# A fused transformer kernel: normalization and most of a router moved beside the preparation of the first queries

## The chip, the cores and the metric

The kernel runs on one core of a Trainium2 chip. The metric is the time of one execution on the device, in microseconds (us); lower is better. Three runs of the kernel before gave 1553.31, 1564.46 and 1556.97 us; their median, 1556.97 us, is the time that the forecast stands against. Engines: PE is TensorE, DVE is VectorE, ACT is ScalarE, POOL is GpSimd, SP is the engine that issues most of the DMAs.

## The reference

Eight sequences of 512 tokens with 128 channels pass six blocks, each with a layer normalization in front and an addition to `x` behind:

```
x = x + 0.5 * L0_ffn(layernorm(x))     # mixture of experts
x = x + L0_attn(layernorm(x))          # 16 heads, latent attention, causal
x = x + 0.5 * L0_ffn(layernorm(x))     # the same experts again
x = x + 0.5 * L1_ffn(layernorm(x))     # channel mixing with the token before
x = x + L1_attn(layernorm(x))          # 16 heads, chunk mask
x = x + 0.5 * L1_ffn(layernorm(x))
```

The mixture of experts is what the change is about. A router of three layers (128 to 512, 512 to 512, 512 to 8, the first two with bias and relu) gives eight logits to each token; softmax, the best two of eight, each expert takes at most 80 tokens of a sequence, two layers per expert, and the outputs are added up with the gates as weights ("combining").

## The kernel before

Everything is in float32 but the attention scores, whose queries and keys are split into three bfloat16 parts. Sequences go in pairs: pair `m` of the experts has sequences `s` = 0 and 1. Attention goes by instances `a` (one sequence, one layer), each with 16 heads, 256 heads in all. For each pair the steps are:

- `stats`, `apply`, `turn`: layer normalization. DVE takes the statistics (L957 to L962), POOL the inverse root (L759), DVE applies it (L972), PE transposes the result (L1170), ACT copies it out (L817). The name is ("stats", d, l, i): d = 0 and 1 are the buffers of the experts' sequences, d = 2 that of the attention.
- `h1` (four matmuls of 128x512), `h2` (four steps of four such matmuls), `lg`, `lgt`: the router up to its logits. ACT takes h1 and h2 out (L832). The router of pair 1, sequence 1, keeps h1 in the same buffer that holds the matrix of the combining of pair 0, sequence 1, so it can start only behind that.
- `exp`, `find`, `mark`, `weights`, `pos`: softmax, choice, places. `send` (POOL, an indirect DMA of rows into DRAM), `fetch` (SP, the sorted rows back), `xd` (transposes).
- `f1`, `f2`, `dt`, `eo`, `comb`: the experts, the matrix of the combining, and the combining, 20 matmuls of 128x128; DVE adds its result to x (L1070).
- `q`, `v`, `k`: the projections of an attention instance. ACT and DVE take q and k out (L878, L1078), POOL splits them (L772, L774); `spread` stores the parts to DRAM (SP), `rep` loads them back laid out for eight heads (SP, six DMAs of 192 KB each time).

What sets the order: every engine walks through one list, `plan`, and issues its share of each step in that list's order; nothing is reordered. The list begins with `prologue`, all of pair 0 and the first queries. Then come head steps n = -8 to 260, three parts each. In head step n PE computes the scores of head n+8 by query, whose row maxima DVE takes (L1124), and, from n = 0 on, the scores of head n by key, whose exponentials ACT takes (L903) and POOL masks (L797). Weighing of values comes four heads later. The function `lay` deals the other steps over the parts of a stretch of head steps: it starts a new part at each NEXT, and also when a part holds more than `each`; `each` is the smallest share with which all steps fit into the stretch.

All PE work that is not attention goes through two PSUM banks in turn: a step waits until the step two before it has been taken out of its bank. Score matmuls have banks of their own.

```python
def norm(d, l, i):
    return [("stats", d, l, i), NEXT, NEXT, ("apply", d, l, i), NEXT, NEXT, ("turn", d, l), NEXT]
def prepare(a):
    return norm(PAIR, a, batch_of(a)) + [("q", a), ("v", a), ("k", a), ("spread", a), NEXT, ("rep", a, 0)]
def second(m):
    return [("fetch", m, 0)] + interleave([NEXT, NEXT] + arrived(m, 0), experts_norm(m, 1) + router(m, 1))
```

`interleave` shuffles two lists evenly. `arrived` are the two `xd` steps, `ahead(m)` the sends of sequence 1 of pair m beside the normalization and router of sequence 0 of pair m+1. In the prologue NEXT means nothing.

Of the kernel before, what the change touches and what calls it, by code (L numbers as in the profile page):

```python
# [63 lines left out]
def macaron(nc, x, dq, uq, dkv, uk, uv, wo0, rw1, rb1, rw2, rb2, rw3, rb3, ew1, eb1, ew2, eb2,  # L64
            wq, bq, wk, bk, wv, bv, wo, bo, att_scale, w_r, w_k, w_v, mu_r, mu_k, out):
    ctx = ExitStack()
    with ctx:
# [372 lines left out]
        def batch_of(a):  # L440

            return PAIR * BLOCKS[a // PAIR][1] + a % PAIR
# [14 lines left out]
        def interleave(a, b):  # L457

            places = [((i + 0.5) / len(v), j, step) for j, v in enumerate((a, b)) for i, step in enumerate(v)]
            return [step for _, _, step in sorted(places)]  # L460
# [15 lines left out]
        def norm(d, l, i):  # L476
            return [("stats", d, l, i), NEXT, NEXT, ("apply", d, l, i), NEXT, NEXT, ("turn", d, l), NEXT]

        def router(m, s):
            return ([("h1", m, s, c) for c in range(NC)] + [NEXT, NEXT] + [("h2", m, s, c) for c in range(NC)]  # L480
                    + [NEXT, NEXT, ("lg", m, s), NEXT, ("lgt", m, s), NEXT, ("exp", m, s), ("find", m, s), NEXT, ("mark", m, s), NEXT,
                       ("weights", m, s), ("pos", m, s), NEXT])
# [7 lines left out]
        def dispatch(m, s):  # L490
            steps = []
            for k in range(TOPK):
                for t in range(0, NT, 2):
                    steps += [("send", m, s, k, t), ("send", m, s, k, t + 1), NEXT]
            return steps

        def experts_norm(m, s):
            return norm(s, EXPERTS_LN[s][m], PAIR * EXPERTS_PAIR[m] + s)

        def experts(m):  # L500
            steps = [("f1", m, 0, 0), ("f1", m, 0, 1)]
            for e in range(E):
                if e + 1 < E:
                    steps += [("f1", m, e + 1, 0), ("f1", m, e + 1, 1)]
                steps.append(("f2", m, e))
                if e % 4 < 3:
                    steps += [("dt", m, e // 4, c) for c in ((4, 3), (2, 1), (0,))[e % 4]]
                if m + 1 < len(EXPERTS_PAIR):
                    steps.append(("send", m + 1, 0, e // NT, e % NT))
            return steps + [NEXT] + [("eo", m, j) for j in range(3)] + [NEXT]  # L510

        def arrived(m, s):
            return [("xd", m, s, 0), ("xd", m, s, 1)]

        def combine(m, s):
            return [("comb", m, s), NEXT]
# [5 lines left out]
        def prepare(a):  # L522
            return norm(PAIR, a, batch_of(a)) + [("q", a), ("v", a), ("k", a), ("spread", a), NEXT, ("rep", a, 0)]
# [9 lines left out]
        def lay(first, last, steps):  # L533

            count = NB * (last + 1 - first)

            def places(each):
                at, held, found = 0, 0, []
                for step in steps:
                    if step == NEXT or held >= each:  # L540
                        at, held = at + 1, 0
                    if step != NEXT:
                        found.append((at, step))
                        held += SHARE.get(step[0], 0)
                return found

            each = 1
            while places(each)[-1][0] >= count and each < MOST:
                each += 1
            for at, step in places(each):  # L550
                at = min(at, count - 1)
                ticks[first + at // NB, at % NB].append(step)
# [5 lines left out]
        def needed(a):  # L558

            return NH * a - LEAD  # L560
# [4 lines left out]
        def second(m):  # L565

            return [("fetch", m, 0)] + interleave([NEXT, NEXT] + arrived(m, 0), experts_norm(m, 1) + router(m, 1))

        def ahead(m):

            sent = dispatch(m, 1) + [("fetch", m, 1)]
            if m + 1 < len(EXPERTS_PAIR):
                sent = interleave(sent + [NEXT, NEXT], experts_norm(m + 1, 0) + router(m + 1, 0))
            else:
                sent += 6 * [NEXT]
            return sent + arrived(m, 1)

        prologue = (experts_norm(0, 0) + interleave(router(0, 0), experts_norm(0, 1))
                    + interleave(dispatch(0, 0) + [("fetch", 0, 0)], router(0, 1)) + arrived(0, 0)
                    + ahead(0) + experts(0) + combine(0, 0) + prepare(0) + combine(0, 1) + [("rep", 0, 1)])  # L580
        MARGIN = 6
        assert NH * 2 - LEAD - MARGIN >= NH - UNIT + TAKE_AT
        lay(FIRST + 4, FIRST + 4 + 4, prepare(1))
        lay(FIRST, needed(2) - MARGIN - 1,
            second(1) + ahead(1) + experts(1) + combine(1, 0) + combine(1, 1))

        MIXED = (3, 5, 6, 7)
        for k, m in enumerate((2, 3, 4, 5, 6, 7), 1):
# [820 lines left out]
```

## Time and profile before

| | |
|---|---|
| median of three runs | 1556.97 us |
| the profiled execution, its own time | 1561.93 us |
| its span, first to last instruction | 1560.2 us |
| PE busy | 1326.6 us, 85% |
| DVE busy | 931.0 us, 60% |
| mean granted clock of TensorE | 0.924 |
| first scores of head 0 (PE) | 191.76 us |
| first row maximum of head 0 (step -8) | 192.5 us |
| first row maximum of head 8 (step 0) | 238.5 us |
| first row maximum of head 24 (step 16) | 328.7 us |

### The profile page before, as it was taken

What the parts mean: (1) busy time and instruction counts of PE and PEld (TensorE: products, weight loads), DVE (VectorE), ACT (ScalarE), POOL (GpSimd) and SP (SyncE); (2) the same over time, 40 slices, a digit from 0 to 9 for tenths busy, and PEclk for the clock granted to TensorE, in tenths of its full rate; (3) what the DMA queues carried; (4) which work ended last, traced back from release to release, by engine and by line L of the source; (5) the groups of instructions that cost most, each with busy time, mean ns of one, the idle gap of its engine ahead of it and who ended that gap; (6) DMA issues with size and microseconds to landing.
All of it is one profiled execution on the core that took longest, in us unless ns stands there. A gap on an engine that the chain in (4) does not pass through costs nothing.

```text
span 1560.2 us, 25567 instructions
## 1 busy us (share of the span) xinstructions
PE 1326.6 (85%) x8280; PEld 752.5 (48%) x8280; DVE 931.0 (60%) x3688; ACT 711.2 (46%) x1491; POOL 559.7 (36%) x1287
## 2 busy tenths in 40 slices
PE   1878488999999999889999999799998798887885
PEld 1336334654466447544574457443664365433442
DVE  6113254765577547665667556844767477786772
ACT  1222124554455445454455444554546364554553
POOL 1121113442344245343444334333544333334331
PEclk9988788999999999999999999999999999998888
DMA  7000201112020202021121102020211102022000
GB/s 222 17 25 7 73 28 46 47 31 65 14 87 12 82 9 77 20 63 34 35 66 61 34 13 87 11 82 5 64 36 45 52 21 73 19 79 74 23 16 14
DMA packets 49194, 72.97 MB, mean 47 GB/s; under 512 B 7113, under 2 KB 40796, under 8 KB 44454
## 3 DMA queue, kind: packets, MB, share of 16 engines
q1 hardware_dynamic: 41398, 61.72, 13.2%
q10 hardware_dynamic: 3568, 6.22, 1.3%
q0 software_dynamic: 4096, 3.40, 0.8%
q8 instruction: 67, 1.10, 0.3%
q14 instruction: 65, 0.53, 0.1%
HBM read 51.76 MB, written 24.36 MB: 49 GB/s over the span
## 4 chain that ended last, share of the span: by engine, by line
PE 63%; DVE 20%; issue 5%; DMA 3%; ACT 3%; POOL 3%; SPq 1%; POOLq 0%; DVEq 0%; ACTq 0%
PE ps L1158 58%; DVE ps L1124 7%; DVE xn L972 2%; PE ps L1170 2%; DVE stats L957 2%; DMA krep<-k_out 2%; PE ps L1359 1%; DVE dispt L1087 1%; PE ps L1348 1%; DVE mv L960 1%; DVE qmax L1124 1%; POOL sent L766 1%; DMA k_out<-kparts 1%; DVE x L1098 1%; DVE dispt L1095 1%
## 5 line engine op out<-in xcount | busy, mean ns | idle before, releaser
L1124 DVE CUSTOM_DVE_ANT_0 ps<-ps,mask 128x512 f32<-128x512 f32 (+3 forms) x1024 | 487.8, 510 | 316.9 <-PE ps L1158 313.7
L903 ACT ACTIVATE prob<-ps 128x384 f32<-128x384 f32 (+1 forms) x768 | 396.0, 525 | 385.9 <-PE ps L1158 381.8
L797 POOL TENSOR_SCALAR_AFFINE_SELECT prob<-prob 128x128 f32<-128x128 f32 (+1 forms) x768 | 268.9, 355 | 619.9 <-ACT prob L903 615.6
L1158 PE MATMUL ps<-krep,qrep 96*128 96x512 bf16 (+3 forms) x1024 | 284.4, 320 | 101.4 <-DVE qmax L1124 75.5
L1158 PE MATMUL ps<-qrep,krep 99*128 99x512 bf16 (+3 forms) x1024 | 280.2, 316 | 3.8 <-ACT prob L903 3.1
L1158 PEld LDWEIGHTS ps<-krep,qrep 96*128 96x128 bf16 x1024 | 96.1, 100 | 347.6 <-DVE qmax L1124 207.4
L1158 PE MATMUL ps<-dispt,rw_sb 128*128 128x512 f32 x480 | 215.9, 594 | 1.6 <-ACT dispt L832 1.6
L1158 PE MATMUL ps<-prob,vaug 128*9 128x512 f32 (+3 forms) x2048 | 182.3, 453 | 0.6 <-POOL prob L797 0.6
L766 POOL DMA_INDIRECT sent<-xn,to_row x128 | 127.5, 996 | 92.5 <-DVE to_row L1025 51.1
L1124 DVE DVE_READ_ACCUMULATOR2_ANT qmax<- 128x1 f32 x1024 | 144.0, 141 | 0.0
L1158 PEld LDWEIGHTS ps<-dispt,rw_sb 128*128 128x128 f32 x480 | 89.3, 190 | 96.7 <-issue 91.1
L832 ACT ACTIVATE work<-ps,bias 128x512 f32<-128x512 f32 x60 | 41.2, 687 | 164.9 <-PE ps L1158 164.9
L759 POOL TENSOR_TENSOR rstd<-veps,half 128x4 f32<-128x4 f32 x48 | 49.0, 1020 | 172.4 <-DVE veps L962 172.4
L1158 PEld LDWEIGHTS ps<-qrep,krep 99*128 99x128 bf16 x1024 | 92.9, 102 | 32.5 <-ACT prob L903 14.2
L1158 PE MATMUL ps<-xd,ew_sb 128*128 128x160 f32 x512 | 95.3, 323 | 3.1 <-DVE xt L1078 2.0
L1158 PEld LDWEIGHTS ps<-xd,ew_sb 128*128 128x128 f32 x512 | 81.9, 204 | 11.5 <-DVE xt L1078 2.8
L1158 PE MATMUL ps<-hx,ew_sb 128*128 128x160 f32 x512 | 82.8, 305 | 1.9 <-ACT hx L852 0.8
L1158 PE MATMUL ps<-xt,rw_sb 128*128 128x512 f32 x128 | 78.7, 715 | 1.8 <-ACT xt L817 1.6
L1158 PEld LDWEIGHTS ps<-hx,ew_sb 128*128 128x128 f32 x512 | 74.3, 192 | 11.8 <-issue 6.8
L1158 PEld LDWEIGHTS ps<-hx,dispt 128*128 128x128 f32 x640 | 74.0, 193 | 4.6 <-ACT hx L867 1.9
L1158 PE MATMUL ps<-hx,dispt 128*128 128x128 f32 x640 | 74.6, 276 | 1.5 <-ACT hx L870 1.5
L1158 PEld LDWEIGHTS ps<-prob,vaug 128*9 128x9 f32 x2048 | 37.8, 90 | 60.8 <-issue 35.3
(163 smaller groups left out, 1499.2 us busy)
## 6 DMA issues: line engine op xcount, KB each, us to landing
qrep<-q_out SPq DMA_DIRECT2D x96, 192.0 KB
krep<-k_out SPq DMA_DIRECT2D x96, 192.0 KB
q_out<-qparts SPq DMA_DIRECT2D x16, 384.0 KB, 2.5
k_out<-kparts SPq DMA_DIRECT2D x16, 384.0 KB, 2.5
dispt<-sent SPq DMA_DIRECT2D x16, 342.5 KB, 3.2
ew_sb<-L_ffn_eW ACTq DMA_DIRECT2D x1, 2048.0 KB, 13.0
x<-L_attn_x SPq DMA_DIRECT2D x8, 256.0 KB, 4.9
sent<-xn,to_row POOLq DMA_INDIRECT x128
```

The source lines that it names most:

```text
L759: pool.tensor_tensor(rstd[d][:, :], veps[d][:, :], half[:, :], ALU.pow).then_inc(ln_rstd[d], 1)
L766: pool.indirect_dma_start(out=sent[s], out_offset=bass.IndirectOffsetOnAxis(ap=to_row[s][:, k, t:t + 1], axis=0), in_=rows[s][:, t, :], in ...
L797: pool.affine_select(out=v, in_=v, compare_op=ALU.is_ge, fill=0.0, base=0, pattern=blocks_of + [[1, P]], channel_multiplier=-1).then_inc(c ...
L832: act.activation(dst(m, s)[:, c, :], bank(room(name, m, s, c)), ACT.Relu, bias=bias[:, col + c:col + c + 1]).then_inc(taken[nth[name, m, s ...
L903: act.activation(prob[:, k % PRING, PROB_AT[b]:PROB_TO[b]], bank(B0 + score_bank(k, b), 0, width(b)), ACT.Exp).then_inc(ex, 1)
L957: ins = dve.bn_stats(stats[d][:, t, :], xs[i][:, t, :])
L960: ins = dve.bn_aggr(mv[d][:, t, :], stats[d][:, t, :])
L972: ins = dve.tensor_scalar(xn[d][:, t, :], xs[i][:, t, :], mv[d][:, t, 0:1], rstd[d][:, t:t + 1], ALU.subtract, ALU.mult)
L1087: dve.scalar_tensor_tensor(dst, xdiff[s], bias[:, col:col + 1], xt[s][:, 0:T], ALU.mult, ALU.add).then_inc(mix[s], 1)
L1124: ins = dve.tensor_tensor_reduce(out=v, in0=v, in1=mask[:, T - size:T], scale=1.0, scalar=LOWEST, op0=ALU.add, op1=ALU.max, accum_out=qmax ...
L1158: return pe.matmul(o, left, right, start=start, stop=stop, skip_group_check=True)
L1170: ins = pe.transpose(bank(b, to * P, (to + 1) * P), src[:, t, :], ident[:, :])
```

## The change

Both combinings of pair 0 now stand one behind the other ahead of `prepare(0)`. The preparation of the first queries is interleaved with the first part of `second(1)`: the fetch of sequence 0 of pair 1, the normalization of sequence 1 of pair 1, and its router up to `h2` number 2 of 0 to 3 (the last two of these steps behind `prepare(0)`). The rest of `second(1)` and all that follows is dealt over the same stretch of head steps, -8 to 17, as before.

```diff
+        BEHIND = second(1).index(("h2", 1, 1, 2)) + 1
         prologue = (experts_norm(0, 0) + interleave(router(0, 0), experts_norm(0, 1))
                     + interleave(dispatch(0, 0) + [("fetch", 0, 0)], router(0, 1)) + arrived(0, 0)
-                    + ahead(0) + experts(0) + combine(0, 0) + prepare(0) + combine(0, 1) + [("rep", 0, 1)])
+                    + ahead(0) + experts(0) + combine(0, 0) + combine(0, 1)
+                    + interleave(prepare(0), second(1)[:BEHIND - 2]) + second(1)[BEHIND - 2:BEHIND] + [("rep", 0, 1)])
...
         lay(FIRST, needed(2) - MARGIN - 1,
-            second(1) + ahead(1) + experts(1) + combine(1, 0) + combine(1, 1))
+            second(1)[BEHIND:] + ahead(1) + experts(1) + combine(1, 0) + combine(1, 1))
```

The change adds two lines, so later line numbers are two higher.

PE from the last transposes of the experts' outputs to the first scores, before (`hx,dispt` is a combining, `ident,xn` a `turn`, `xt,aq`, `av,xt` and `xt,ak` are q, v and k):

```order
L1258 MATMUL ps<-ident,xd 128x128 x10
L1158 MATMUL ps<-hx,dispt 128x128 x20
L1170 MATMUL ps<-ident,xn 128x128 x4
L1158 MATMUL ps<-xt,aq 128x512
L1158 MATMUL ps<-av,xt 128x128 x4
L1158 MATMUL ps<-xt,ak 128x512
L1158 MATMUL ps<-hx,dispt 128x128 x20
```

The same place on PE after the change (`xt,rw_sb` is h1, `dispt,rw_sb` is h2, four matmuls a step):

```order
L1260 MATMUL ps<-ident,xd 128x128 x10
L1160 MATMUL ps<-hx,dispt 128x128 x40
L1172 MATMUL ps<-ident,xn 128x128 x8
L1160 MATMUL ps<-xt,rw_sb 128x512
L1160 MATMUL ps<-xt,aq 128x512
L1160 MATMUL ps<-xt,rw_sb 128x512
L1160 MATMUL ps<-av,xt 128x128 x4
L1160 MATMUL ps<-xt,rw_sb 128x512
L1160 MATMUL ps<-xt,ak 128x512
L1160 MATMUL ps<-xt,rw_sb 128x512
L1160 MATMUL ps<-dispt,rw_sb 128x512 x12
```

The second combining moved ahead of the first turn, one h1 stands ahead of each of q, v and k and one behind, and three h2 stand behind them.

DVE around the combinings, before, up to the first row maximum (`x<-x,ps` adds a combining):

```order
L1062 TENSOR_SCALAR xd<-ps,bias 128x2x80
L1070 TENSOR_TENSOR x<-x,ps 128x512
L957 BN_STATS stats<-x 128x6 x4
L960 BN_AGGR mv<-stats 128x2 x4
L962 TENSOR_SCALAR veps<-mv 128x4
L972 TENSOR_SCALAR xn<-x,mv,rstd 128x128 x4
L1078 SCALAR_TENSOR_TENSOR xn<-ps,zcol,qparts 128x512
L1078 SCALAR_TENSOR_TENSOR xt<-ps,zcol,kparts 128x512
L1070 TENSOR_TENSOR x<-x,ps 128x512
L1124 ISA ps,qmax<-ps,mask 128x512
```

The same on DVE after the change:

```order
L1064 TENSOR_SCALAR xd<-ps,bias 128x2x80
L1072 TENSOR_TENSOR x<-x,ps 128x512 x2
L959 BN_STATS stats<-x 128x6 x4
L962 BN_AGGR mv<-stats 128x2 x4
L964 TENSOR_SCALAR veps<-mv 128x4
L959 BN_STATS stats<-x 128x6 x4
L962 BN_AGGR mv<-stats 128x2 x4
L964 TENSOR_SCALAR veps<-mv 128x4
L974 TENSOR_SCALAR xn<-x,mv,rstd 128x128 x8
L1080 SCALAR_TENSOR_TENSOR xn<-ps,zcol,qparts 128x512
L1080 SCALAR_TENSOR_TENSOR xt<-ps,zcol,kparts 128x512
L1126 ISA ps,qmax<-ps,mask 128x512
```

Both additions, and the second normalization's statistics, now stand ahead of the first `apply`.

PE in the first head steps, before (`krep,qrep` are scores by query, four a head):

```order
L1158 MATMUL ps<-krep,qrep 128x512
L1158 MATMUL ps<-krep,qrep 128x256
L1158 MATMUL ps<-krep,qrep 128x128
L1158 MATMUL ps<-krep,qrep 128x384
L1158 MATMUL ps<-krep,qrep 128x512
L1158 MATMUL ps<-krep,qrep 128x256
L1158 MATMUL ps<-krep,qrep 128x128
L1158 MATMUL ps<-krep,qrep 128x384
L1170 MATMUL ps<-ident,xn 128x128 x4
L1158 MATMUL ps<-krep,qrep 128x512
L1158 MATMUL ps<-xt,rw_sb 128x512
```

PE in the first head steps after the change (`ident,dispt` is xd, `work,rw_sb` lg, `fold,work` lgt):

```order
L1160 MATMUL ps<-krep,qrep 128x512
L1160 MATMUL ps<-dispt,rw_sb 128x512 x4
L1160 MATMUL ps<-krep,qrep 128x256
L1160 MATMUL ps<-krep,qrep 128x128
L1160 MATMUL ps<-krep,qrep 128x384
L1232 MATMUL ps<-ident,dispt 128x128 x4
L1160 MATMUL ps<-krep,qrep 128x512
L1160 MATMUL ps<-work,rw_sb 32x512 x4
L1160 MATMUL ps<-krep,qrep 128x256
L1160 MATMUL ps<-krep,qrep 128x128
L1160 MATMUL ps<-fold,work 128x8 x4
```

The router's last h2 and its logits stand where the normalization stood, and what followed in steps -3 to 15 moved up by four to five steps.

## Rows read from the trace of the kernel before

**Rows 1.** The page, chain that ended last, shares by engine.
```profile
PE 63%; DVE 20%; issue 5%; DMA 3%; ACT 3%; POOL 3%; SPq 1%; POOLq 0%; DVEq 0%; ACTq 0%
```

**Rows 2.** The chain before head 0: start us, us, what.
```profile
159.22 4.72 PE ps L1158 x40
...
163.96 0.70 DVE x L1070
...
164.68 0.88 DVE stats L957 x4
...
166.25 1.05 POOL rstd L759
...
167.33 1.12 DVE xn L972 x4
...
168.50 0.67 PE ps L1170 x4
...
169.85 5.73 PE ps L1158 x12
...
175.60 0.70 ACT kparts L878
...
176.32 0.76 DVE xt L1078
...
185.06 6.66 DMA krep<-k_out
```

**Rows 3.** Stretches between first combining and head 2.
```profile
core 0: us, PE busy (x) PEld busy (x) DVE busy (x) ACT busy (x) POOL busy (x), PEclk, DMA share, GB/s
...
163.90:168.50 4.60, 0.02 (x1) 0.00 (x1) 3.22 (x14) 0.00 (x0) 1.04 (x1) 1.00 0.00 0
168.50:175.60 7.10, 6.41 (x18) 3.96 (x19) 0.75 (x1) 1.88 (x4) 1.76 (x2) 0.54 0.01 2
175.60:180.30 4.70, 4.66 (x40) 4.47 (x39) 0.76 (x2) 0.69 (x1) 1.77 (x2) 0.97 0.33 112
180.30:191.70 11.40, 0.00 (x0) 0.00 (x0) 0.69 (x1) 0.00 (x0) 0.00 (x0) 0.61 0.48 146
191.70:203.20 11.50, 7.80 (x19) 3.17 (x20) 7.65 (x35) 1.29 (x2) 1.01 (x1) 0.50 0.39 113
```

**Rows 4.** PE in time, head steps -6 to 1: start us, us, instructions.
```profile
203.60 1.02 PE L1158 MATMUL ps<-xt,rw_sb 128*128 128x512 f32 x2
...
244.70 2.07 PE L1158 MATMUL ps<-xt,rw_sb 128*128 128x512 f32 x2
```

**Rows 5.** Stretches of head steps, columns as in Rows 3.
```profile
192.50:238.50 46.00, 34.40 (x128) 15.49 (x126) 27.57 (x130) 10.92 (x19) 6.65 (x11) 0.83 0.15 45
207.10:218.50 11.40, 11.40 (x33) 4.99 (x33) 4.44 (x24) 2.05 (x4) 1.84 (x5) 1.00 0.00 0
260.10:328.70 68.60, 66.58 (x485) 45.98 (x484) 40.73 (x164) 32.33 (x74) 25.27 (x56) 0.95 0.10 28
331.00:333.10 2.10, 2.10 (x25) 0.90 (x23) 1.89 (x9) 1.54 (x4) 0.98 (x3) 1.00 0.06 14
366.60:372.90 6.30, 6.30 (x32) 2.54 (x30) 2.48 (x12) 2.75 (x6) 0.99 (x3) 1.00 0.39 125
372.90:387.00 14.10, 11.05 (x82) 5.30 (x82) 11.98 (x67) 5.90 (x14) 4.84 (x11) 0.78 0.02 7
333.10:337.60 4.50, 2.78 (x21) 0.89 (x20) 4.43 (x24) 3.21 (x7) 2.54 (x6) 1.00 0.31 78
397.70:409.80 12.10, 12.10 (x38) 5.75 (x37) 2.64 (x13) 4.06 (x9) 4.08 (x10) 1.00 0.03 9
192.50:328.70 136.20, 120.78 (x676) 70.78 (x675) 77.58 (x331) 53.35 (x111) 43.19 (x92) 0.89 0.13 38
```

## The prediction

> **What bounds the kernel now.** The shares of the chain of work that ended last come first: PE carries 63% of it [rows 1], so work taken from PE counts in full only where PE is what the chain runs through. The change touches the stretch from the first combining (159.2 us) to head step 16 (328.7 us), and nothing stands in another order from step 18 on. So I read the chain through that stretch in order of time, then the stretches of it with each engine's busy time.
>
> Two stages follow each other. From 159.2 to 191.8 us one thread of work leads from the first combining over the normalization, q, k, POOL's split, the store and the load to the first scores [rows 2]. PE is idle in it twice: 4.6 us under the normalization and 11.4 us under the stores and loads [rows 3]. In the head stage it depends on the step: in the stretch of three h2 PE is busy in all of the 11.4 us, while over steps -8 to -1 together it is busy in 34.4 of 46.0 us [rows 5]; DVE's maxima and chains through several engines hold the others. The clock falls with the idle time: behind the 4.6 us gap the granted clock is 0.54, then 0.97 while the combining runs, 0.61 and 0.50 in and behind the 11.4 us gap [rows 3]. An h1 takes 2.07 us in a slow stretch and 1.02 us in a fast one [rows 4]; I use 2.0 and 1.0.
>
> **The change, part one: the first scores come later.** Before, the second combining ran under POOL's split of the keys and cost nothing. Now:
> - DVE adds both combinings before it takes statistics, and PE needs 4.72 us for the second [rows 2]: +4.7 us, all on the thread.
> - The second statistics stand in front of the first `apply` on DVE. They take 1.5 us (164.68 to about 166.2), and POOL's root (1.05 us and its hand-overs) runs beside them [rows 2]: +0.4 us.
> - h1 number 0 stands ahead of q and needs the second normalization: its `apply` 1.12 us behind the first, a turn of 0.67, a copy of about 0.6. Before, q started 1.35 us after the turn's start [rows 2]; now h1 starts about 2.5 us after it: +1.15 us.
> - h1 number 0 itself. The idle time ahead of it (4.6 us before, about 5 us now) has the same shape, so I expect the slow clock again: +2.0 us (1.0 at the fast one).
> - From the start of q to the end of k: 5.73 us before [rows 2]. Now v stands in q's bank and must wait until ACT and DVE have taken q, which takes 0.70 + 0.76, some 1.5 us, by the same step of k [rows 2]; h1 number 1 runs in that wait. With q still slow and the others fast: 2.0 + 1.5 + 1.0 (v) + 1.0 (h1) + 1.0 (k) = 6.5: +0.8 us.
>
> Sum +9.0 us. All fast it would be 4.7 + 0.4 + 1.15 + 1.0 - 0.2 = 7.0; slow until the end of k, with five steps of 2.0 in the last term, 4.7 + 0.4 + 1.15 + 2.0 + 4.3 = 12.5. From the end of k (175.6) to the first scores (191.8) it is 16.2 us of ACT, DVE, POOL and DMAs [rows 2], which the change leaves alone: the fetch on SP moves ahead of `spread`, but waits only for sends that are long done and for the first combining. So the first scores move from 191.8 to about 200.8.
>
> Behind k, PE runs an h1 (1.0), waits for k's bank (0.6 more) and runs three h2. Three of them with the score matmuls between took 11.4 us [rows 5]; without some 0.9 of scores, 10.5, or 3.5 each. In all 12.1 of the 16.2 us: hidden, with 4.1 us idle left. That cover is the point of the change, and if the h2 ran slow it would be gone (third rival).
>
> **Part two: what the head stage loses.** Steps -8 to 15 took 136.2 us [rows 5]. They lose a normalization, four h1 and three h2; the rest is dealt over the same steps, so everything moves up by four to five steps. I price the new steps by rows in which the same sequence stands.
> - Step -8, last h2 and an xd: step 24, with the same two, took 6.3 us [rows 5], of which about 1.0 was scores by key that step -8 lacks. The clock at that point is open (below): 5.3 fast, 9 slow; I take 7.
> - Steps -7 to -5, logits to sends and an `apply`: steps 25 to 27 took 14.1, DVE busy in 11.98 [rows 5]; I take 13, between.
> - Step -4, statistics, apply, turn: 4.5, as step 18 [rows 5].
> - Step -3, three h1, a turn and q: a bare step is 2.1 [rows 5], less 0.9, with 4.3 of added work: 5.5, and up to 8.5 slow behind those DVE-bound steps; 6.5.
> - Step -2, v, h1, k: 4.5 in the same way, with waits.
> - Step -1, three h2: 12.1 in step 31 [rows 5], less 0.9 for scores by key: 11.2.
>
> Sum 46.7, so 47, with 43.5 and 51 as ends, against 46.0 before: the run-up is no shorter, but has done more. Steps 0 to 15 then hold what steps 4 to 15 held, 68.6 us, less one h2 (3.5), plus four bare steps of 2.1 [rows 5]: 73.5, and 1 us for the start-up that step 0 always has: 74.5, with 72.5 and 77 as ends. Together 121.5 (116 to 128) against 136.2: -14.7 us (-8 to -20). Of this 10.5 is the three h2, which stood where PE never idled.
>
> **Sum:** +9.0 - 14.7 = -5.7 us; ends -13 and +4.5. The profiled execution took 1561.93 us, 5 us above the median of the runs and inside their spread; the change in it is the same length, so I put it on the median: 1556.97 - 5.7, about 1551 us. The runs spread by 11 us, so less than 1% (15.6 us) can't be told from no change.
>
> **Rivals.** *First, the run-up pays nothing back (1555).* If normalization and h1 in steps -7 to -5 lay in time that DVE and its waits held anyway (PE was idle in 11.6 of 46.0 us there [rows 5]), only the three h2 come off: +9.0 - 10.5 = -1.5. For it: h1 steps stand beside maxima. Against: with h1 at 2.0 in the slow stretch [rows 3, 4], PE was the later one there.
>
> *Second, the filled gap keeps the clock up (1547).* Before, PE stood idle for 11.4 us and the first 11.5 us of heads ran at 0.50 [rows 3]. Now 4.1 us remain idle. If the clock holds through them, step -8 costs 5.3 instead of 7, and the h1 of step -3 may be quick too: 3 to 4 us more gain, -9.5. The Trainium skill, "TensorE: Matmul & The Clock Gate", section "HAM oscillation", asks for just this, to leave no long idle gaps on PE since each makes the next matmuls start slow. Against it: the 4.6 us gap was enough to bring 0.54 behind it [rows 3], and 4.1 is close to that.
>
> *Third, slower (1562): the clock stays low through the prologue.* Then k ends 12.5 us late, at 188.1, and the h1 (2.0) and three h2 (7 each) run to about 211, past the landing of the keys at 204; the scores stand behind them in PE's queue. The first scores are 19.5 us late, the gain stays 14.7: +4.8. It decides where an h2 takes more than (16.2 - 1.6) / 3 = 4.9 us. Against it: before, the clock was back at 0.97 some 7 us after PE's restart, with q, v and k alone as work [rows 3].
>
> That the steps don't move as described I leave out: the listed orders of PE and DVE show them moved. The DMAs also stay as they were, but for one fetch.
>
> **How the numbers follow.** Forecast 0.50 (1551, by itself 1546 to 1557); first rival 0.22, second 0.18, third 0.10. The ends of the sum, -13 and +4.5, give 1544 and 1561.5; the range 1543 to 1562 holds the forecast, the second rival, the first, and about half of the third. Over 1% faster needs more than the best end together with luck of the runs: 0.04. Over 1% slower needs the third rival and half of the gain lost: 0.03. Within 1%: 0.93.
>
> **What would show it.** In the profile of the changed kernel: the first scores of head 0 near 201 us (198.8 to 204); q starting about 9 us after the second combining ends; three h2 in one piece at about 3.5 us each that end some 4 us ahead of the first scores; first row maximum of head 8 near 248.5 and of head 24 near 323 us, and from step 18 on the same step times. I am wrong if the h2 run at 7 us, if the first scores come later than 204, or if steps 0 to 15 take over 77 us, which would mean that something other than PE holds them.

## The result and the profile after

The changed kernel took 1546.93 us (median of 11 runs, 1543.32 to 1552.1) against 1557.53 us before (11 runs): ratio 0.9931, interval [0.9913, 0.995], some 10.6 us faster. The forecast was 1551 us, 5.7 us faster; the measured time lies inside the range that was given, 1543 to 1562, but the gain is nearly twice the forecast one. Run again on another occasion beside the kernel before (`e10_changed_again`), it gave 0.9933.

The profiled execution of the changed kernel took 1545.28 us, its span 1543.5. That is 16.7 us less than the profiled one of before, of which 10.2 us lie in the stretch that the change touches: from the start of the first combining to head step 16 it was 169.5 us (159.22 to 328.7), and is 159.3 (156.53 to 315.8). The other 6.5 us lie ahead of the first combining (2.7) and behind step 16 (3.8), where no instruction moved; over the medians they are not there, so I take them for the spread between executions. Of the 10.2, up to 2.5 us may be of that kind too: one step ran slow in the profiled execution of before (shown below). Below, times are counted from the start of the first combining where two kernels are compared.

The chain of the changed kernel through the stretch, in order of time (start us, us, what), answers to [rows 2]:

```profile
156.53 9.18 PE ps L1160 x80
...
165.80 0.70 DVE x L1072
...
166.53 0.88 DVE stats L959 x4
...
169.48 1.04 POOL rstd L761
...
170.55 1.13 DVE xn L974 x4
...
171.72 1.13 PE ps L1172 x4
...
173.53 8.74 PE ps L1160 x18
...
182.29 0.70 ACT kparts L880
...
191.75 6.51 DMA krep<-k_out
...
198.31 6.64 PE ps L1160 x11
```

Both combinings run in one piece (9.18 us), the addition on the chain is now the second one (165.80, 9.3 us after the start instead of 4.7), and from the first h1 to the end of k it is 8.74 us. The first scores stand 41.8 us after the start of the first combining, against 32.5 before; in `e10_changed_again`, the same kernel once more, it is 41.2.

Stretches of the changed kernel, columns as in [rows 3], answering to [rows 3] and [rows 5]:

```profile
core 0: us, PE busy (x) PEld busy (x) DVE busy (x) ACT busy (x) POOL busy (x), PEclk, DMA share, GB/s
...
165.80:170.50 4.70, 0.02 (x1) 0.03 (x1) 4.44 (x23) 0.00 (x0) 2.06 (x2) 0.89 0.01 2
170.50:182.30 11.80, 10.98 (x27) 5.32 (x28) 1.87 (x5) 4.56 (x8) 1.78 (x3) 0.61 0.05 19
182.30:194.60 12.30, 11.44 (x26) 4.55 (x25) 0.75 (x1) 2.74 (x4) 1.77 (x2) 1.00 0.35 107
194.60:198.30 3.70, 0.00 (x0) 0.00 (x0) 0.00 (x0) 0.69 (x1) 0.00 (x0) 0.80 0.52 166
198.30:203.60 5.30, 5.29 (x7) 2.35 (x8) 0.76 (x2) 0.00 (x0) 0.00 (x0) 0.50 0.51 159
199.00:206.60 7.60, 7.37 (x24) 2.94 (x23) 2.29 (x11) 1.28 (x2) 0.00 (x0) 0.69 0.37 118
199.00:243.20 44.20, 36.09 (x129) 16.14 (x129) 25.38 (x123) 10.46 (x18) 13.38 (x20) 0.79 0.18 57
243.20:315.80 72.60, 69.37 (x513) 47.92 (x512) 48.80 (x196) 37.13 (x85) 28.86 (x71) 0.93 0.12 34
199.00:315.80 116.80, 105.46 (x640) 64.05 (x640) 74.18 (x318) 47.59 (x102) 42.25 (x91) 0.88 0.14 43
```

From the end of k to the first scores, some 16 us, PE had 4.66 us of combining and then 11.4 us of idle time before [rows 3]; now it has 11.44 us of work (182.3 to 194.6) and then 3.7 us of idle time. From the first row maximum to step 16 it is 116.8 us instead of 136.2 (117.4 in `e10_changed_again`): PE is busy 15.3 us less (120.8 to 105.5) and idle 4.1 us less (15.4 to 11.3). So the account is +9.2 us for the later first scores and -19.4 for the head stage.

Whom PE waited for in steps -8 to -1 (us in total, times, longest), before:

```profile
PE ps L1158 <- DVE chosen L1004: 3.0, 1, 3.0
PE ps L1158 <- DVE xn L1078: 1.2, 1, 1.2
```

and in the changed kernel:

```profile
PE ps L1160 <- DVE chosen L1006: 1.4, 1, 1.4
PE ps L1160 <- DVE xn L1080: 0.5, 1, 0.5
```

The steps `mark` and `pos` and the taking of q and k of instance 1 stood on top of each other in steps -3 to -1; now `mark` and `pos` are in step -6, three steps ahead of q, and 2.3 us of waits went with that.

### The profile page after: what moved, and what is told of

The parts are those of the page before. It is cut to its first block, busy times and chain, and to the rows that moved or that the text cites. A ratio compares the mean times of both kernels' runs of the same rounds, so it can differ in the third digit from the quotient of the medians.

```text
span 1543.5 us, 25566 instructions
## 1 busy us (share of the span) xinstructions
PE 1325.0 (86%) x8280; PEld 746.9 (48%) x8280; DVE 930.4 (60%) x3688; ACT 711.6 (46%) x1491; POOL 561.5 (36%) x1287
## 4 chain that ended last, share of the span: by engine, by line
PE 63%; DVE 22%; issue 5%; DMA 3%; ACT 2%; POOL 2%; SPq 1%; POOLq 0%; DVEq 0%; ACTq 0%
PE ps L1160 58%; DVE ps L1126 7%; DVE xn L974 2%; DVE stats L959 2%; PE ps L1172 2%; DMA krep<-k_out 2%; PE ps L1361 1%; DVE dispt L1089 1%; DVE qmax L1126 1%; DVE mv L962 1%; PE ps L1350 1%; POOL sent L768 1%; DVE x L1100 1%; DMA k_out<-kparts 1%; DVE dispt L1097 1%
## 5 line engine op out<-in xcount | busy, mean ns | idle before, releaser
L834 ACT ACTIVATE work<-ps,bias 128x512 f32<-128x512 f32 x60 | 41.2, 687 | 171.3 <-PE ps L1160 171.3
L1160 PEld LDWEIGHTS ps<-xd,ew_sb 128*128 128x128 f32 x512 | 78.5, 196 | 14.1 <-DVE xt L1080 2.8
L1160 PE MATMUL ps<-xt,rw_sb 128*128 128x512 f32 x128 | 73.8, 672 | 3.0 <-ACT xt L819 2.8
L1172 PE MATMUL ps<-ident,xn 128*128 128x128 f32 x192 | 40.2, 347 | 32.5 <-DVE xn L974 30.9
```

The source lines that it names most:

```text
L834: act.activation(dst(m, s)[:, c, :], bank(room(name, m, s, c)), ACT.Relu, bias=bias[:, col + c:col + c + 1]).then_inc(taken[nth[name, m, s ...
L1160: return pe.matmul(o, left, right, start=start, stop=stop, skip_group_check=True)
L1172: ins = pe.transpose(bank(b, to * P, (to + 1) * P), src[:, t, :], ident[:, :])
```

## The experiments

The theory: the first scores are late by what stands on the thread ahead of k, what stands behind k is free as long as it ends before the keys are loaded, and the head stage gets back the PE work that is taken out of it. Its rivals: *the clock*, the gain comes from the filled gap and the clock that it keeps up; and *the dealing*, the gain comes from the thinner spread of the remaining steps, since `lay` found a smallest share of 1 for each part where it had found 6. (The expectation of `e8_dealt_ten` speaks of 5 and 10. The lists that the two kernels build show 1 and 6, and a share of 10 deals differently from the kernel before.) Each ratio is to the kernel before, run beside it.

**Only the combinings in the new order** (`e1_comb_first`), the router left where it was:

```diff
-  experts(0) + combine(0, 0) + prepare(0) + combine(0, 1) + [("rep", 0, 1)]
+  experts(0) + combine(0, 0) + combine(0, 1) + prepare(0) + [("rep", 0, 1)]
```

> The kernel before with one edit: the second combining of pair 0 (and its addition) ahead of the preparation of the first queries; all of pair 1's router stays in the head steps. Theory (the thread to the first scores pays for what stands ahead of k, the head stage gets back the PE work that is taken out of it): the first scores come 4.7 us later after the start of the first combining, 37.2 instead of 32.5 us, the head stage is as long as before, so about 5 us slower, ratio 1.003. Rival, the clock (the gain comes from a filled gap and the clock it keeps): PE is idle still longer here, so the same or slower by more than 5 us. Rival, the dealing (the gain comes from the other spread of steps 0 to 15): the dealing is that of before, so no gain, and it has no word on the delay.

Ratio 1.0017, [1.0001, 1.0033]. Its chain:

```profile
157.03 9.18 PE ps L1158 x80
...
172.65 5.12 PE ps L1158 x12
...
193.80 0.62 PE ps L1158
```

First scores after 36.8 us, 4.2 us later than before (q to k ran 0.6 us faster, 5.12 against 5.73 [rows 2]), and the head stage is about as long as before (135.6 against 136.2 us; step 8 was 2.5 us quicker in it, step -6 1.3 us slower). The order of the combinings alone costs, and nothing pays for it. 1.0030 lies inside the interval.

**q, v and k ahead of the moved work** (`e2_qkv_first`): the changed kernel with turn, q, v, k in one piece.

```diff
-  interleave(prepare(0), second(1)[:BEHIND - 2]) + second(1)[BEHIND - 2:BEHIND] + [("rep", 0, 1)]
+  [("fetch", 1, 0), ("stats", PAIR, 0, 0), ("stats", 1, 1, 3), ("apply", PAIR, 0, 0), ("apply", 1, 1, 3)]
+  + prepare(0)[prepare(0).index(("turn", PAIR, 0)):]
+  + [step for step in second(1)[:BEHIND] if step[0] in ("turn", "h1", "h2")] + [("rep", 0, 1)]
```

> The changed kernel with one edit: q, v and k directly behind the first turn, and the second turn, the four h1 and the three h2 behind k. Theory: first scores about 4 us earlier than in the changed kernel (37 to 38 us after the start of the first combining instead of 41.8), since the second normalization's turn and three h1 leave the thread; the work behind k is then about 15.8 us long against 16 us of stores and loads, so it just fits; the head stage stays; ratio to before 0.990 (0.988 to 0.993). If the moved work overran the loads, the first scores would wait on it. Rival, the clock: no better than the changed kernel. Rival, the dealing: the same as the changed kernel, 0.993.

Ratio 0.9908, [0.9886, 0.9929]; first scores after 38.3 us instead of 41.8, 0.3 later than expected. The last h2 ends at 37.4, 0.9 us ahead of them, so the work just fits. The last load of the keys took 8.2 us from issue to landing here, 1.7 more than in the changed kernel; why, stays open. The stretch in front of the first scores, and step -8:

```profile
193.60:194.40 0.80, 0.00 (x0) 0.00 (x0) 0.00 (x0) 0.69 (x1) 0.00 (x0) 1.00 0.44 133
194.90:200.10 5.20, 4.97 (x24) 2.14 (x22) 2.29 (x11) 1.28 (x2) 0.00 (x0) 1.00 0.44 132
```

With under 1 us of idle time the granted clock stays at 1.00 and step -8 takes 5.2 us; in the changed kernel, behind 3.7 us of idle time, it takes 7.6 at 0.69. That is the worth of the clock between these two executions: 2.4 us. With a gap of 3.7 to 3.9 us, step -8 took 7.0 in `e4_add_later` and 8.0 in `e10_changed_again`.

**The fourth h2 as well** (`e3_four_h2`):

```diff
-  BEHIND = second(1).index(("h2", 1, 1, 2)) + 1
+  BEHIND = second(1).index(("h2", 1, 1, 3)) + 1
```

> The changed kernel with the fourth h2 of the same router also in the prologue. Theory: PE stood idle for 3.75 us ahead of the first scores, the fourth h2 takes 3.44 us at the fast clock, so the first scores stay where they are and step -8 loses the h2 that took 5.6 us there in the slow clock: 3 to 5 us faster than the changed kernel, ratio 0.990 to 0.991. Rival, the clock: the gap is closed altogether, so the clock stays up over steps -8 and -7 too, with the same sign; the granted clock there is to show it. Rival, the dealing: 0.993, as the shares of steps 0 to 15 stay.

Ratio 0.9916, [0.9892, 0.9941], just short of what was expected, and with its interval not apart from the changed kernel's. First scores after 41.5 us as expected; steps -8 to -1 are 3.7 us shorter (40.5). Steps -8 and -7:

```profile
199.00:201.30 2.30, 1.61 (x12) 0.79 (x14) 2.23 (x12) 0.60 (x1) 0.00 (x0) 0.92 0.51 157
201.30:207.30 6.00, 5.07 (x23) 2.33 (x15) 3.46 (x24) 0.99 (x3) 0.00 (x0) 0.50 0.30 94
```

The h2 is gone from step -8, but the granted clock is 0.50 in step -7, which takes 6.0 us instead of 4.5. So the gain here is the work that left, less what the clock took back; the clock that the rival needed did not stay.

**The second addition later on DVE** (`e4_add_later`): PE's order unchanged, DVE adds the second combining behind the first `apply`.

```diff
-  "comb": lambda m, s: add_step(PAIR * EXPERTS_PAIR[m] + s, "comb", m, s),
+  "comb": lambda m, s: None if (m, s) == (0, 1) else add_step(PAIR * EXPERTS_PAIR[m] + s, "comb", m, s),
+  "plus": lambda m, s: add_step(PAIR * EXPERTS_PAIR[m] + s, "comb", m, s),
...
+  i = steps.index(("apply", PAIR, 0, 0)) + 1
+  return steps[:i] + [("plus", 0, 1)] + steps[i:]
```

> The changed kernel with one edit: DVE adds the second combining to x behind the first queries' apply instead of ahead of their statistics; PE's order is unchanged. Theory: PE runs the second combining while DVE and POOL normalize, so the 4.7 us come off the thread and PE has no gap of 4.8 us ahead of the first turn; first scores about 5 to 7 us earlier than in the changed kernel (35 to 37 us after the start of the first combining instead of 41.8), more than 4.7 if the clock stays up for h1 and q; the head stage as in the changed kernel; ratio 0.989 to 0.990. Rival, the clock alone: a gain only if the granted clock over h1 and q rises. Rival, the dealing: 0.993.

Ratio 0.989, [0.9868, 0.9912]; first scores after 36.3 us, 5.5 less than in the changed kernel. The second combining, then the two turns and the first h1, then q to the end of k:

```profile
162.40:167.00 4.60, 4.56 (x41) 4.36 (x40) 4.30 (x23) 0.00 (x0) 1.83 (x2) 1.00 0.31 80
167.00:171.60 4.60, 2.61 (x10) 1.40 (x11) 1.86 (x6) 1.20 (x2) 0.25 (x1) 0.93 0.00 0
171.60:178.10 6.50, 6.26 (x18) 2.67 (x17) 0.75 (x1) 3.35 (x6) 1.77 (x2) 0.79 0.03 12
```

PE and DVE are both busy through the 4.6 us that follow the first combining. The first h1 starts 12.5 us after the first combining instead of 17.0; the other 1.0 us lies between it and the end of k, where the changed kernel itself took 8.74 us in one execution and 7.9 in the other. So in the change it was not the second combining that cost the 4.5 us, but DVE's addition that stood in line for it.

**Nine matmuls of h2 left out**, in the kernel before (`e5_lean_before`) and in the changed one (`e6_lean_after`): one of four in each of h2 number 0 to 2 is left, and nothing else is taken out.

```diff
-  for k in range(NC):
+  few = (m, s) == (1, 1) and c < NC - 1
+  for k in range(NC - 1 if few else 0, NC):
```

> The kernel before, with 9 of the 12 matmuls of the three h2 in question left out (one matmul in place of four in h2 number 0, 1 and 2 of pair 1, sequence 1; all waits stay). In the kernel before they stand in head step -4, where PE had no idle time. Theory: 9 matmuls of 0.86 us come off, steps -8 to -1 are 7 to 8 us shorter, ratio 0.995. Rival, the clock: less work on PE means no gain, or less than 3 us. Rival, the dealing: no gain, since the dealing stays.

> The changed kernel with the same 9 matmuls left out; there they stand behind k, under the stores and loads of the first keys. Theory: what is hidden is worth nothing, so the first scores stay at 41.8 us after the first combining (within 1 us) and the ratio to before stays at 0.993 (0.991 to 0.995), however much PE work is gone; step -8 may cost 1 us more, as PE idles some 11 us again ahead of it and the clock falls earlier. Rival, the clock: without the work that fills the gap the first steps are slow as in the kernel before, 3 us or more are lost, ratio 0.995 or above. Rival, the dealing: 0.993.

In the kernel before: ratio 0.9958, [0.9945, 0.9971]; steps -8 to -1 take 38.3 us instead of 46.0. Step -4, which took 11.3 us, and steps -8 to -1:

```profile
205.50:209.70 4.20, 4.20 (x16) 1.74 (x15) 4.13 (x22) 2.53 (x4) 1.85 (x5) 1.00 0.00 0
190.90:229.20 38.30, 26.40 (x110) 12.04 (x108) 27.46 (x132) 11.01 (x19) 6.74 (x11) 0.81 0.18 54
```

In the changed kernel: ratio 0.9939, [0.9922, 0.9955], first scores after 41.1 us, 117.5 us from the first row maximum to step 16 against 116.8, though PE again stands idle for 11.4 us ahead of them:

```profile
186.60:198.00 11.40, 0.03 (x1) 0.04 (x2) 0.00 (x0) 0.69 (x1) 0.00 (x0) 0.67 0.46 142
198.60:316.10 117.50, 105.84 (x640) 64.33 (x640) 74.34 (x318) 47.62 (x102) 42.12 (x91) 0.87 0.14 43
```

The same 7.7 us of matmuls are worth 7.7 us of steps -8 to -1 at the old place (7.2 us of the medians) and nothing at the new one. This shows the theory's core, and that an empty gap costs at most about 0.5 us in step -8 (8.1 against 7.6, and 8.0 in `e10_changed_again`).

**Both better orders together** (`e7_qkv_first_add_later`), the list of `e2_qkv_first` with `("plus", 0, 1)` behind the first `apply`.

> The two better orders together: q, v and k directly behind the first turn, the second turn, four h1 and three h2 behind k, and the second combining added to x behind the first apply. Theory: 4.7 us and 3.5 to 5 us come off the same thread, so k ends about 15 to 16 us after the start of the first combining and the loads would allow the first scores at 31 to 32; the work behind k (about 16.9 us) is now the later one by up to 1 us, first scores at 32 to 33; head stage as in the changed kernel or 2 us less; ratio 0.984 to 0.987. Rival, the clock: no better than either alone, 0.989. Rival, the dealing: 0.993.

Ratio 0.9859, [0.9837, 0.9882], 1535.5 us median: the fastest kernel here, by the ratios some 11 us below the changed one. First scores after 31.5 us, 1 us earlier even than before the change, with all of the moved work still ahead of them. Its chain ahead of the first scores, and step -8:

```profile
171.18 3.87 PE ps L1163 x8
...
175.86 10.54 PE ps L1163 x24
...
186.44 1.68 PE ps L1163 x4
```

```profile
186.90:192.10 5.20, 4.96 (x24) 2.14 (x22) 2.30 (x11) 1.51 (x3) 0.00 (x0) 1.00 0.49 156
```

Now the four h1 and three h2 themselves are on the chain, and the first scores follow the last h2: PE, not the loads, is the later one.

**The dealing**, a share of 10 or of 36 for each part instead of 1 (`e8_dealt_ten`, `e9_dealt_36`), and the changed kernel again (`e10_changed_again`):

```diff
-  each = 1
+  each = 10 if first == FIRST else 1
```

> The changed kernel with the steps of the stretch -8 to 17 dealt with a share of 10 for each part, as they were before the change, instead of 5: pair 1's experts are over at step 9 instead of 14, and the steps behind stand bare. Theory: the work in the stretch is the same, so from the first row maximum to step 16 within 3 us of the changed kernel's 116.9, ratio 0.992 to 0.995. Rival, the dealing: the gain of steps 0 to 15 came from the thinner spread, so most of the gain goes, ratio 0.997 or above.

> The changed kernel with a share of 36 for each part of the stretch -8 to 17: pair 1's experts then run in two head steps, 1 and 2, and steps 4 to 15 stand bare. It asks for the dose of what a share of 10 left open (0.9958 with an interval that reaches to 0.9939, against 0.9931 for the changed kernel). Theory: the work is the same, and while it is worked off in a lump only little of it lies in other engines' time; from the first row maximum to step 16 116 to 122 us, ratio 0.993 to 0.997. Rival, the dealing: the loss grows with the lump, at least twice that of a share of 10, stretch above 124 us, ratio above 0.998.

> The changed kernel itself once more, on the same chip as the share of 36, as its yardstick. All theories: ratio to before 0.993 (0.991 to 0.995), 117 us from the first row maximum to step 16.

Share 10: ratio 0.9958, [0.9939, 0.9977]. Share 36: 1.0049, [1.003, 1.0069]. Share 1, the changed kernel: 0.9933, [0.9912, 0.9953]. From the first row maximum to step 16, share 10 and share 36:

```profile
200.70:319.70 119.00, 105.21 (x640) 63.45 (x640) 73.97 (x318) 48.62 (x102) 42.18 (x91) 0.89 0.14 42
```

```profile
200.60:335.80 135.20, 110.41 (x640) 65.27 (x640) 73.97 (x318) 48.11 (x102) 42.21 (x91) 0.85 0.13 37
```

Whom PE waited for in share 10 and in share 36, the wait for the fetch of the sorted rows:

```profile
PE ps L1232 <- DMA dispt<-sent: 1.7, 1, 1.7
```

```profile
PE ps L1232 <- DMA dispt<-sent: 7.8, 1, 7.8
```

The theory expected at most 122 us at a share of 36, and missed: all of the gain went, as the rival had it. A share of 10 is thicker than the 6 of the kernel before: two h1 fall into one part, where that kernel had one. Even so 17 of the 19 us of the head stage stay in the trace, and 7.1 of some 10.3 us in the medians. So most of the gain does not come from the thinner spread; what 1 against 6 is worth by itself no run shows. The dealing is not free either. The experts of pair 1 come to their rows before POOL has sent them and SP has fetched them, 1.7 us too early at 10 and 7.8 at 36, and not at all in the changed kernel. The worth of 1 against 10 lies between 2 us (the stretches) and 4 us (the ratios, whose intervals overlap). At 36 this wait is less than half of the 18.4 us that the head stage lost; PE was also busy 5 us longer (110.4 against 105.5), and what the rest is stays open.

## Why the prediction was right, and where it was too small

- *The first scores come later: +9.0 us forecast, +9.2 measured (+8.6 in `e10_changed_again`).* Term by term, after against before: the addition 9.3 us after the start instead of 4.7 (+4.5, forecast +4.7); from there to the turn 4.7 instead of 4.5 (+0.1, forecast +0.4); turn to the first h1 3.05 instead of 1.35 (+1.7, forecast +1.15, as the second turn ran slow, 1.13 us); h1 itself 1.9 (forecast 2.0); q to the end of k about 6.9 instead of 5.7 (+1.1, forecast +0.8). `e1_comb_first` has the first of these terms without those of h1 (+4.2 at the first scores), `e2_qkv_first` takes out the ones between the first turn and the end of k (-3.5 against the changed kernel), `e4_add_later` the addition (-5.5).
- *Behind k: 12.1 us of work in 16.2, 4.1 us left.* Measured 12.3 us and 3.7 us left; the three h2 took 10.54 us in one piece. That this work is free is shown by `e6_lean_after`.
- *The head stage: -14.7 us forecast, -19.4 measured. This is the step that failed in size*, at the far end of its bounds (-8 to -20). Steps -8 to -1 took 44.2 us where I had 47, steps 0 to 15 took 72.6 where I had 74.5. Three causes can be read; how the 4.7 us divide among them is not settled. First, I had put the new steps together from rows of other steps, each with its own waits, and so supposed that PE would idle as much as before. It idles 4.1 us less: 1.6 less for `chosen`, 0.7 for q's taking, and a wait for POOL in step 0 of the kernel before, which stood in the sum as 1 us of "start-up", is not there:

```profile
PE ps L1348 <- POOL qmp L788: 1.4, 1, 1.4
```

  Second, step 8 was slow in the profiled execution of the kernel before. Here it is, and the same steps in `e1_comb_first`:

```profile
280.60:287.60 7.00, 6.83 (x36) 4.13 (x35) 3.73 (x16) 3.02 (x9) 1.55 (x6) 0.67 0.49 159
284.40:288.90 4.50, 4.50 (x35) 3.00 (x33) 3.62 (x16) 2.62 (x7) 1.55 (x6) 1.00 0.51 140
```

  These 2.5 us are in the 68.6 from which I priced steps 0 to 15, and in the 136.2, so up to that much of the -19.4 may belong to one execution and not to the change. Third, not everything moved up by four to five steps. The smaller share spreads the rest: `xd` of sequence 1 begins in step 3 instead of 8, but the combinings of pair 1 stand in steps 13 and 14 instead of 14 and 15, so that one bare step was won and not four. `e8_dealt_ten`, with the combinings in steps 8 and 9 and bare steps behind, is close to what I priced at 121.5 us; it took 119.0, the changed kernel 116.8.
- *First rival, the run-up pays nothing back:* refuted; even without the slow step 8, -19.4 is over 6 us more than the 10.5 of the three h2. PE's busy time alone fell by 15.3 us.
- *Second rival, the clock stays up:* it did not, at 3.7 us of idle time (0.50 from 198.3 to 203.6). Its price in step -8, which I had at 1.7 us, is 2.4. That its number, 1547, is the measured one is chance: step -8 took 7.6 us, not its 5.3. Step -3 was quicker than I had it (5.2 us for 6.5, at 0.92), but behind three steps at 0.50, so not because the clock had stayed up. The Trainium skill's advice ("TensorE: Matmul & The Clock Gate", section "HAM oscillation") to leave no long idle gaps holds in `e2_qkv_first` and `e7_qkv_first_add_later`, where under 1 us of idle time was left and the first step ran at 1.00; in `e3_four_h2`, where 1.8 us of the gap were left, the granted clock was 0.50 in step -7 all the same.
- *Third rival, the clock stays low through the prologue:* no; 1.00 from 182.3 to 194.6.
- Step times from step 18 on are those of before (step 18: 4.5 us in both), as forecast.

## What to carry to other kernels

Work moved under an idle gap is worth its full time at the old place if the engine never waits there; test it by leaving some of it out in both places. On the way to the gap, put nothing ahead of the instruction whose result starts the transfers that PE waits for: here the DMAs wait for k, and every step ahead of k, on PE or in line on DVE, costs its own length. Where one list orders several engines, an engine that merely adds a result can hold the thread for a matmul it does not need; let each engine take its part at its own place. And where the rest of a list is dealt by the smallest share that fits, taking work out of it changes the share, and so where all that follows stands.

## What the runs showed of the hardware

- Behind 3.7 us of idle time on PE the granted clock was 0.50 for 5.3 us in the changed kernel; behind 0.9 us in `e2_qkv_first` it was 1.00. In `e4_add_later`, behind 3.7 us as well, step -8 had 0.76 on the mean (7.0 us).
- A short gap did not always keep the clock: in `e3_four_h2`, with 1.8 us of idle time ahead of the first scores and little work behind them, step -8 ran at 0.92 and step -7 at 0.50.
- Six loads of 192 KB that follow each other landed 6.5 us after the last was issued in the changed kernel and 6.7 before, but 8.2 us in `e2_qkv_first`.
- The same steps can run at another clock in another execution: step 8 of the kernel before took 7.0 us at 0.67, and 4.5 and 4.6 us at 1.00 in `e1_comb_first` and `e5_lean_before`, which deal it alike.
